# The last tile's store in a piece of its own, and the order of three steps around the last pair's routing

### What is the reference?

```python
tokens = einsum(patches(x), w) + b                       # 8 images, 36 patches of 16 x 16, D = 256
h = concat([concat([cls, tokens]) + pos, txt], axis=1)   # 8 x 165 rows of 256
q, k, v = split(layernorm(h) @ W_qkv.T)                  # 16 heads of 16, rotary on q and k
h = h + causal_attention(q, k, v) @ W_o.T
x2 = layernorm(h)
top1 = argmax(softmax(x2 @ router_w + router_b))         # one of 8 experts for each row
for i in range(8):
    a, g = split(x2 @ w1[i] + b1[i])                     # 256 -> 2 x 1024
    y = (a * sigmoid(g)) @ w2[i] + b2[i]                 # 1024 -> 256
    h = h + where(top1 == i, y, 0)                       # all in float32
```

### What does the change do?

In GpSimd's expert loop the trip count falls by one. The last tile's store stands alone behind it, without the two gathers ahead of it in the loop, and the closing waits expect one tile less. The clearing of the tile `Xg` is split from `gather_early`, and the last pair's inverse deviation (in `second_norm`) now comes between the two. On TensorE, `route_counts` of the last pair comes ahead of `pick_early`.

```diff
--- before.py
+++ after.py
@@ -596,12 +596,14 @@
                     pool.tensor_tensor(dst[:, :, at:at + DH], src, dst[:, :, 0:DH], ALU.subtract
                                        ).then_inc(pack_lo.sem, 1)
 
+            def clear_early():
+                pool.wait_ge(emb_ready.sem, emb_ready.at(PAIRS - 1, 1))
+                pool.memset(Xg[:, :, :], 0.0).then_inc(cleared.sem, 1)
+
             def gather_early():
-                pool.wait_ge(emb_ready.sem, emb_ready.at(PAIRS - 1, 1))
                 pool.wait_ge(early_in.sem, early_in.at(0, 1))
                 pool.wait_ge(x_in.sem, x_in.before(0))
                 pool.wait_ge(rows_out.sem, rows_out.at(PAIRS - 2, 4))
-                pool.memset(Xg[:, :, :], 0.0).then_inc(cleared.sem, 1)
                 pool.wait_ge(cleared.sem, cleared.at(0, 1))
                 for s in range(2):
                     pool.indirect_dma_start(
@@ -637,8 +639,9 @@
                         pool.wait_ge(pv_ready.sem, pv_ready.at(i, 2))
                     scatter_ids(i - 1, 13)
                 if i == PAIRS - 1:
-                    gather_early()
+                    clear_early()
                 second_norm(i)
+            gather_early()
             low_x2(PAIRS - 1)
             scatter_ids(PAIRS - 1, 12)
 
@@ -685,9 +688,7 @@
             gather_h(0, idx_first[:, :])
             pool.wait_ge(idx_in.sem, idx_in.before(last - 1))
             pool.sem_inc(passed.sem, 1)
-            with pool.Fori(0, last) as g:
-                gather_x(g + 2, of_tile(g + 2))
-                gather_h(g + 1, of_tile(g + 1))
+            def store(g):
                 pool.wait_ge(out_done.sem, out_done.before(g))
                 pool.sem_inc(passed.sem, 1)
                 own_ids(idx_out, idx_out_ready, g, of_tile(g))
@@ -698,8 +699,14 @@
                         out=out[:, :], out_offset=bass.IndirectOffsetOnAxis(ap=idx_out[:, s:s + 1], axis=0),
                         in_=yo[:, s, :], in_offset=None, bounds_check=NTOK - 1, oob_is_err=False,
                     ).then_inc(out_done.sem, 16)
-            pool.wait_ge(x_in.sem, x_in.at(last + 1, 2))
-            pool.wait_ge(h_in.sem, h_in.at(last, 2))
+
+            with pool.Fori(0, last - 1) as g:
+                gather_x(g + 2, of_tile(g + 2))
+                gather_h(g + 1, of_tile(g + 1))
+                store(g)
+            store(last - 1)
+            pool.wait_ge(x_in.sem, x_in.at(last, 2))
+            pool.wait_ge(h_in.sem, h_in.at(last - 1, 2))
 
 
         @block.scalar
@@ -1680,8 +1687,8 @@
                 project_out(i)
             turn_x2(PAIRS - 1, range(2))
             route_logits(PAIRS - 1)
+            route_counts(PAIRS - 1)
             pick_early()
-            route_counts(PAIRS - 1)
             pick_last()
 
             def turn_x(g):
```

### What does the profiler show before the change?

One profiled execution on the slowest core, in us unless ns is written; L12 is line 12 of the kernel. 1 busy time (PEld: TensorE's weight loads), 2 busy tenths in 40 slices (PEclk: granted clock), 3 DMA queues, 4 the chain that ended last, 5 costly groups with the idle time before them and its releaser, 6 DMA issues.

```text
span 353.0 us, 9030 instructions
## 1 busy us (share of the span) xinstructions
PE 280.4 (79%) x3260; PEld 226.8 (64%) x3261; DVE 201.7 (57%) x444; ACT 143.1 (41%) x250; POOL 158.0 (45%) x182
## 2 busy tenths in 40 slices
PE   2207877998899969995883679979999999999930
PEld 1104645695578746773662569878998989898920
DVE  5174877478767895688333447174846556483300
ACT  1011634473367327741730317073545446372200
POOL 6025540171335553425234235554564656474352
PEclk9755998999899989996888559999999999999985
DMA  6757110101010000100176701188879777741110
GB/s 179 246 166 253 55 42 2 37 4 35 7 36 8 17 23 18 26 17 24 32 247 180 262 13 16 48 251 256 278 223 293 200 248 238 226 143 47 42 45 23
DMA packets 30606, 39.78 MB, mean 113 GB/s; under 512 B 6687, under 2 KB 19781, under 8 KB 30570
## 3 DMA queue, kind: packets, MB, share of 16 engines
q10 hardware_dynamic: 13598, 18.36, 17.2%
q1 hardware_dynamic: 13708, 15.55, 14.3%
q0 software_dynamic: 3264, 5.39, 5.3%
HBM read 35.24 MB, written 4.46 MB: 112 GB/s over the span
## 4 chain that ended last, share of the span: by engine, by line
PE 59%; DVE 12%; DMA 11%; issue 7%; POOL 4%; ACT 2%; ACTq 1%; POOLq 1%; DVEq 0%; SPq 0%
PE SC L1301 16%; PE PV L1724 6%; PE X L1724 6%; DVE smax L1029 6%; DMA pos_sb<-in_pos 4%; DMA id_list<-ids,place 3%; PE SC L1381 3%; PE PV L1301 2%; PE SC L1536 2%; DMA xn<-rows_h,idx_h 2%; PE PV L1316 2%; PE X L1301 2%; PE X L1321 2%; PE X L1631 2%; PE SC L1548 2%
## 5 line engine op out<-in xcount | busy, mean ns | idle before, releaser
L1301 PE MATMUL SC<-w_emb_hl,w_hi 128*128 128x208 f16 x512 | 71.4, 257 | 4.0 <-issue 2.2
L1301 PE MATMUL SC<-w_emb_hl,w_lo 128*128 128x208 f16 x256 | 65.7, 257 | 0.0
L1301 PEld LDWEIGHTS SC<-w_emb_hl,w_hi 128*128 128x128 f16 x512 | 48.7, 100 | 6.3 <-issue 2.6
L866 ACT ACTIVATE w_emb_hl<-SC,b_gate 128x208 f32<-128x208 f32 x64 | 27.6, 432 | 55.2 <-PE SC L1301 53.4
L596 POOL TENSOR_TENSOR pack<-qk,pack 128x256 f16<-128x256 f32 x24 | 15.6, 672 | 56.2 <-ACT pack L742 56.2
L1266 DVE SCALAR_TENSOR_TENSOR w_lo<-w_raw,w_hi 128x1024 f16<-128x1024 f32 x28 | 34.4, 1227 | 9.4 <-ACT w_hi L887 9.4
L1724 PE MATMUL PV<-w_raw,u 128*104 128x256 f32 x128 | 38.5, 382 | 0.0
L1239 DVE SCALAR_TENSOR_TENSOR u<-SC,b_lin,w_emb_hl 128x208 f32<-128x208 f32 x64 | 25.8, 429 | 21.7 <-ACT w_emb_hl L866 21.4
L1724 PE MATMUL X<-w_raw,u 128*104 128x256 f32 x128 | 38.1, 379 | 0.0
L1029 DVE TENSOR_REDUCE smax<-SC 128x8 f32<-128x1024 f32 (+2 forms) x28 | 31.6, 1155 | 4.0 <-PE SC L1416 4.0
L697 POOL DMA_INDIRECT out<-O,idx_out x16 | 25.9, 1616 | 11.6 <-issue 11.3
(11 more groups left out here) (213 smaller groups left out, 581.7 us busy)
## 6 DMA issues: line engine op xcount, KB each, us to landing
w_raw<-in_w ACTq DMA_DIRECT2D x64, 256.0 KB, 5.1
w_raw<-in_w SPq DMA_DIRECT2D x32, 256.0 KB, 6.1
patch_sb<-in_patches SPq DMA_DIRECT2D x4, 303.0 KB, 4.0
rows_h<-h SPq DMA_DIRECT2D x8, 128.0 KB
rows_x<-x_hl SPq DMA_DIRECT2D x8, 128.0 KB
w_emb_hl<-in_w_emb ACTq DMA_DIRECT2D x3, 256.0 KB, 5.1
w_raw<-in_w_qkv SPq DMA_DIRECT2D x1, 768.0 KB, 13.2
h<-in_txt SPq DMA_DIRECT2D x8, 91.0 KB
```

What stands on the lines that cost most here:

```text
L866: act.activation(sigm[:, k % 2, :], up_banks[k % 4][:, TT:2 * TT], ACT.Sigmoid, scale=1 / WS, bias=b1_gate[u][:, k:k + 1]).then_inc(sig_do ...
L1301: ins = pe.matmul(dst, a, b, start=(n == 0), stop=(n == len(terms) - 1))
```

### What were the times without the change?

| what | value |
|---|---|
| median of 3 runs | 354.16 us (351.77 to 355.36) |
| the profiled execution, its time | 355.26 us |
| its span | 353.0 us |
| mean granted TensorE clock | 0.892 of full speed |
| TensorE matmul busy | 280.4 us (79%) |
| VectorE busy | 201.7 us (57%) |
| GpSimd busy | 158.0 us (45%) |
| ScalarE busy | 143.1 us (41%) |
| DMA | 39.78 MB, mean 113 GB/s |
| chain of waits by engine | PE 59%, DVE 12%, DMA 11%, issue 7%, POOL 4% |

### What happened to the run time?

The kernel now needs 2.5% less time.

The kernel with the change takes 345.78 us in the median of four runs (344.38 to 347.86), beside 354.5 us for the kernel before (four runs): a ratio of 0.9753 with a 95% interval of 0.9707 to 0.9799. On another chip, timed again beside the kernel before, it took 344.58 against 353.29 us: 0.9764 (0.9721 to 0.9807). Both say 8.7 us less.

The account below looks back on a forecast made before the run. It took two stretches to set the time, neither bound by a busy engine: the last store and the last pair's deviation, both waiting on GpSimd. 354.2 - 4.6 - 2.3 = 347.3 us, range 344.6 to 350.2.

Parts of the forecast that it names:

- The end: Last tile's stores on GpSimd: without four gathers of nonexistent tiles, first store near 339.6 us, GpSimd done 4.6 us sooner.
- The deviation: Routing stage, last pair: computed before clearing and early gather, it ends near 191.3 us, 2.8 us sooner; 2.3 us counted.
- the half microsecond taken off for stretched landings: Chain behind the deviation: 2.3 of the 2.8 us counted, as landings under the weight loads may stretch.
- The early gather: Routing stage: starts some 1.7 us later, lands near 198 us; its 0.85 us TensorE turn costs near zero either way.
- The other side: Late early gather stalls picks and first tile, scatter's landing grows by what was won, store's copy starts late: 355.5 us.

### Why was the prediction right in its direction, and where its terms were off?

The forecast was 347.3 us with a range of 344.6 to 350.2, from two gains: 4.6 us at the end and 2.3 us in the routing stage. Measured were 345.78 us, and by the medians two gains of about 4.7 and 4.0 us. **The main cause of the faster time is the last tile's store.** In its last round GpSimd had to issue four gathers for tiles that don't exist, and the first pair of them waited for a turn that TensorE makes in the middle of the last tile's second product; so the store started 4.88 us after its output was ready. With the store behind a loop of one round less it starts 0.51 us after it. The stretch from the last output to the end of the span was 13.67 us before and 13.7 us with only the routing stage changed; it was 8.92 us with the change and with the store alone. The second cause is that the last pair's inverse deviation no longer stands behind the early gather, and that its counts, moved with it, don't stand behind the turn that now waits for that gather: with the counts put back TensorE stood 6.34 us ahead of them, and with the deviation put back behind that gather the kernel took 348.55 us, where the kernel before took 353.29 and the whole change 344.58 beside it.

- **The end, said to bring 4.6 us, by a first store 0.7 us after its half is ready:** right. The first store started 0.94 us after its half was ready (336.25 us), and the second issue ended 2.82 us behind the last output, where it had been 7.22. That is 4.40 us; the other 0.35 us came behind the last instruction, where 6.45 us became 6.10. With the gather of residual rows kept ahead of the store, 0.29 us was lost: the issues behind the last turn cost, and those ahead of it hardly do. The Trainium skill, Perfetto Trace Analysis, "DMA Instruction — SWDGE (GPSIMD)", says that the profile's end of a GpSimd DMA is when its descriptors are made and not when the data is there. The trace agrees: the early gather's second instruction ended at 195.14 us and its reader waited until 201.04.

- **The deviation, said to end 2.8 us sooner, of which 2.3 us would reach the first tiles:** the direction was right, and the size isn't settled. In the two traces it ended 2.78 us sooner after the moments it waits for, and the last output came 2.65 us sooner, 0.25 us of which the moments had already brought. The medians say 4.0 us (348.55 us with the deviation put back, 344.58 without; an estimate from the spread of the runs is 1.9 to 6.0). From the moments to the last output it was 149.4, 148.9 and 146.2 us in three traces of kernels with the old order, and 144.8 to 147.5 us in five with both moves: 1.7 us less in the mean. So 2.3 us is inside what was measured. But both things that it was made of were off. One trace had been read as if its wait were fixed: from the moments to the deviation's end it was 4.21 us there, but 3.19 and 5.85 us in the other two of the old order, as the deviation stood behind a load of ids whose landing isn't tied to the moments. In all six traces with the deviation ahead it was 1.42 or 1.43 us. So the deviation ends 1.8 to 4.4 us sooner, by when the ids land. And the half microsecond taken off for stretched landings was far too small: the last ids' scatter landed 4.4 to 4.6 us behind its third issue in the three traces of the old order, and 5.4 to 6.8 us in the five with the deviation ahead and the weight loads in their place. In the trace after it was 6.4, so 2.0 of the 3.1 us by which it was issued sooner were lost there. The DMA engines moved 347 GB/s from 200 to 204 us in that trace, and 96 in the trace before. With four weight loads moved under that scatter it took 7.8 us, beside 5.9 without. That the sum came near all the same is in part luck.

- **The early gather, said to land near 198 us with a turn that costs near zero either way:** this step missed. In the first trace after it landed 6.89 us behind the start of its second issue, and its reader started at 201.04 us; the forecast had allowed about 4.5 (1.7 us later than 191.78, there near 198), which is what a gather takes in the later stage (4.77 us), where the DMA engines moved 29 GB/s (212 to 228 us of the trace before) and not 245. The move did not make that landing longer: in two further traces of the old order it was 6.7 to 7.0 us and 6.2 to 6.5, hidden there as TensorE had work until then. The ids came at 191.6 us, as the load of ids could only be issued at 189.63 (186.46 before), when the scatter of the earlier ids had landed. So the turn was on the chain, and the first tile started just 1.15 us sooner than before, where the deviation ended 3.03 us sooner. And the place of the counts was not worth zero, but decided whether the middle gained: with the deviation ahead and the counts behind the turn, TensorE stood 6.34 us, and the kernel took 349.92 us beside 349.47 for the store alone. With the counts ahead and the deviation back it was 4.74 us below the kernel before, the store's share. Either move alone earned nothing that was measured, both together about 4 us. The Trainium skill, DMA: Bandwidth & Descriptors, "Anatomy of one DMA — SWDGE (gpsimd) path", gives about 2.0 us and the bytes at 436 GB/s for such a DMA; for 104 rows of 1 KB an estimate from it is 2.2 us. The traces differ: 5.9 to 7.0 us from the second issue, with 245 GB/s moving between 190 and 200 us in the trace after, and the measurement decides.

- **The other side, 355.5 us, from a late gather, a longer scatter landing and a late store:** two of its parts came. The gather was late, but with the counts ahead it held up only the first tile, and not the scatter of ids. The scatter's landing grew by 2.0 us, though by less than was won. The store's copy behind the loop didn't start late: GpSimd had idled 6.71 us in front of it.

What stays open is how much of the 4 us the two moves bring, and why the early gather takes about 6 to 7 us to land. Issuing four of the weight loads later changed nothing in that landing (turn at 198.28 us against 198.46). Which path the routing stage ends on is close, too: of the traces of the old order two had the first tile's residual rows last on the chain and one the picks into the first tile.

### What carries over to other kernels?

A software-pipelined loop that prefetches ahead of its store makes the last round pay for prefetches of nothing, and where one of them waits for a late event, the last store waits with it: peel the last store, and read the gain as the distance from the last output to the end of the span. Where an engine's short step on the critical path stands behind one that waits for a DMA, its worth varies with that wait, so look at more than one trace before sizing it, and look for transfers behind it that now start beside others and may land more slowly. And when one engine's step is moved up, look for the next engine whose own queue puts a DMA wait in front of what it has to do with the result: here neither of the two moves earned anything measurable without the other.

### What did the runs show of the hardware?

- The moments of the last pair came at 191.29 us with the store alone changed and at 188.48 in the change with the counts put back, though up to 188 us the two programs differ only in the place of one clearing. TensorE's granted clock from 180 to 185 us was 0.53 in the first and 1.00 in the second; of nine traces the earliest moments came at 188.16 us and the latest at 191.92, both with the clearing moved. The windows of the first and then of the second kernel (busy time of each engine, granted clock, DMA share, GB/s):

```profile
180.00:185.00 5.00, 3.49 (x25) 3.18 (x25) 1.51 (x5) 0.79 (x2) 0.00 (x0) 0.53 0.69 189
```

```profile
180.00:185.00 5.00, 4.18 (x35) 3.23 (x35) 2.60 (x9) 1.94 (x5) 1.83 (x2) 1.00 1.07 187
```

- The first expert tile ran at either clock level. In the trace after, the granted clock was 0.50 (1.2 GHz) from 200 to 212 us, and the tile's first 96 products took 11.53 us; in a second trace of the same kernel it was 0.81 from 200 to 204 us and 0.62 from 204 to 208, so partly at 1.00 (2.4 GHz), and they took 10.39. In the stretch before it, from 190 to 200 us, TensorE was busy for 4.65 us in the first trace and for 5.66 in the second. Every later tile's took 8.56 in both. The windows of after:

```profile
200.00:204.00 4.00, 2.93 (x20) 2.30 (x20) 1.48 (x8) 0.00 (x0) 2.99 (x3) 0.50 1.01 347
204.00:208.00 4.00, 1.81 (x12) 1.60 (x12) 1.91 (x10) 0.52 (x1) 0.01 (x1) 0.50 0.11 18
208.00:212.00 4.00, 4.00 (x25) 3.49 (x24) 0.89 (x3) 1.81 (x3) 0.00 (x0) 0.50 0.14 23
```

- The ids of the first three pairs, scattered by GpSimd, landed between 6.8 and 10.8 us after the last of the three issues, for the same bytes; they are what the early gather waits for. It was 6.8, 7.8 and 8.8 us in the three traces with the clearing behind the load of ids, and 8.0 to 10.8 in the six with the clearing right behind these issues. Whether the clearing has a part in it was not tried.
